# Row sums from the writers of x, squares on ScalarE, in a decoder layer on one core

## Chip, cores and metric

One core of a Trainium2 chip. The metric is the device time of one execution in microseconds (us); of two kernels the one with the smaller median is the faster.

## What is computed

One decoder layer over x, 2048 rows of 256 values (fp32), in three residual steps. Each begins with a layer norm, `(x - mean) * rsqrt(var + 1e-5)`, along the 256 values.

```
x = x + attention(layernorm(x))                 # causal, one head of 256
x = x + rmsnorm(layernorm(x)) @ W_in.T + b_in   # plus a table of patch values, gathered by row
x = x + fp8_ffn(layernorm(x))                   # quantized, 256 x 256, plus bias
```

The patch values come from `ctx_2048`: an rms norm, a gain and a decaying sum along the patches; which patch belongs to a row follows from running sums of `patch_lens`. The output is x.

## The kernel before

The 2048 rows are 16 tiles of 128. A program of steps `(kind, tile, part)` is laid out by `make_plan` (L238): each kind has a due time in the tables at the top of the file (`AT`, `AT_FIRST`, `HEAD`, `TURNS`, `BEHIND`, `FILL`, `SIDE`), in units of its own. `in_order` (L311) sorts the steps for each engine by due time plus that engine's `LAG` for the kind or its class, and then carries out the hand-listed `MOVES`. Every engine runs its list in that fixed order, and the lists meet only through semaphores.

Around 0 to 50 us stand the weights, the first norm (`xstat`, `xroot`, `xn`), the transposes `turn_x`, the projections `proj` and the squares of the patch rows (`square`). From then on the tiles of attention run: `score` (TensorE into a bank S_B, copied by VectorE with its row maximum), `exp` (ScalarE), `turn_p` (transposes into T_B, copied as a high part PT_h by ScalarE, L841, and a low part PT_l by VectorE, L1168), `pv` (TensorE into O_B) and `attn_out` (VectorE writes x, L1209). Well behind them, as `BEHIND` says, come for the same tile `patch` (GpSimd adds the patch rows to x, `add_patches` L645), `turn_y`, `h`, `x2` (VectorE writes x again, L1227), `z` (the third norm, L1117), `bits` (rounding to fp8 on VectorE and GpSimd, `round_rows` L651), `turn_q`, `ffn` and `store`. For the last tile (`TAIL` = 1) patch, rounding and store run on VectorE instead of GpSimd.

The statistics of a row of x are made in all three norms in `row_stats` (L1095): two VectorE instructions, of which the first goes over the 256 values:

```
dve.bn_stats(stats[:, no % 2, :], row).then_inc(stats_ready, 1)
dve.wait_ge(stats_ready, no + 1)
dve.bn_aggr(mv[:, col, :], stats[:, no % 2, :]).then_inc(mv_ready, 1)
```

GpSimd then forms var + eps (`padded_var`, L639) and its power of -0.5 (`rsqrt_of_var`, L718, pow at L727); in the last tile VectorE forms var + eps itself. `patch` waits for the statistics since it overwrites x.

TensorE also runs filler: `FIRST_HOT` small matmuls at the start (L903), and `HOT` of them ahead of a step (`keep_hot`, L905, issued after the wait for the step's bank and before its other waits). They write a bank that the step overwrites.

Of the kernel before, what the change touches and what calls it, by code (L numbers as in the profile page):

```python
# [8 lines left out]
BF16 = mybir.dt.bfloat16  # L9
# [38 lines left out]
AT_FIRST = {'score': [1], 'top': 3, 'exp': [1.5], 'turn_p': [9.8], 'pv': [14.6], 'attn_out': 16.0}  # L48

HEAD = [-89.0, -66.6, -57.3, -54.8, -52.0, -44.8, -33.8, -51.2, -56.2, -47.6, -47.2, -41.8, -30.8, -27.2,  # L50
 -29.3, -28.7, -29.7, -16.0, -14.2, -16.2, -10.3, -48.9, -46.3, -34.6, -26.6, -42.5, -31.5, -6.0,
 -4.6, -1.3, 3.0, 8.4, -26.1, -21.1, -19.2, -15.3]
# [5 lines left out]
        'turn_y': -0.5,  # L58
        'h': -0.3,
        'turn_q': -1.1,  # L60
        'ffn': -1.3},
 'ACT': {'S': 0.2,
# [41 lines left out]
MOVES = {'PE': [[('fold_b', 1, 0), ('xstat', 7, 0)], [('proj', 0, 1), ('proj', 0, 0)],  # L104
        [('proj', 0, 3), ('proj', 0, 2)], [('proj', 1, 0), ('score', 0, 0)],
        [('turn_x', 2, 0), ('proj', 1, 4)], [('xroot', 3, 0), ('ends_limb', 0, 0)],
# [21 lines left out]
        [('pv', 7, 0), ('patch', 4, 0)], [('turn_y', 4, 0), ('ffn', 1, 0)],  # L128
        [('turn_p', 8, 1), ('turn_p', 8, 0)], [('ffn', 2, 0), ('h', 4, 0)],
        [('pv', 8, 0), ('store', 3, 0)], [('turn_p', 8, 2), ('bits', 4, 0)],  # L130
        [('h', 5, 0), ('x2', 5, 0)], [('turn_p', 9, 1), ('turn_p', 9, 0)],
        [('score', 10, 2), ('score', 10, 1)], [('z', 5, 0), ('score', 10, 2)],
        [('gather', 7, 0), ('z', 5, 0)], [('turn_p', 9, 3), ('store', 4, 0)],
        [('pv', 9, 1), ('turn_p', 9, 3)], [('ffn', 4, 0), ('x2', 6, 0)],
        [('h', 6, 0), ('ffn', 4, 0)], [('turn_p', 10, 0), ('exp', 10, 2)],
        [('score', 11, 0), ('gather', 8, 0)], [('score', 11, 1), ('store', 5, 0)],
        [('turn_p', 10, 2), ('pv', 10, 0)], [('h', 7, 0), ('x2', 7, 0)],
        [('pv', 10, 1), ('h', 7, 0)], [('turn_q', 6, 0), ('patch', 8, 0)],
        [('pv', 10, 2), ('top', 11, 0)], [('turn_y', 8, 0), ('store', 6, 0)],
        [('ffn', 6, 0), ('bits', 7, 0)], [('score', 12, 0), ('turn_p', 11, 0)],  # L140
        [('turn_p', 11, 1), ('score', 12, 1)], [('turn_y', 9, 0), ('gather', 10, 0)],
        [('turn_p', 13, 0), ('attn_out', 12, 0)], [('turn_p', 13, 1), ('turn_p', 13, 0)],
        [('h', 11, 0), ('x2', 11, 0)], [('score', 14, 2), ('score', 14, 1)],
        [('pv', 13, 1), ('pv', 13, 0)], [('score', 15, 0), ('store', 10, 0)],
        [('turn_p', 14, 0), ('exp', 14, 2)], [('turn_p', 14, 1), ('h', 12, 0)],
        [('ffn', 11, 0), ('patch', 13, 0)], [('turn_y', 13, 0), ('ffn', 11, 0)],
# [19 lines left out]
 'DVE': [[('xstat', 6, 0), ('xroot', 1, 0)], [('xstat', 7, 0), ('turn_w', 3, 0)],
         [('xstat', 8, 0), ('xn', 6, 0)], [('xstat', 9, 0), ('turn_x', 1, 1)],
         [('proj', 0, 3), ('square', 0, 2)], [('proj', 2, 0), ('blend', 0, 13)],
         [('ends_limb', 0, 0), ('xroot', 3, 0)], [('proj', 2, 3), ('ends_int', 0, 0)],
         [('turn_x', 3, 0), ('exp', 1, 1)], [('top', 2, 0), ('exp', 2, 0)],  # L170
         [('proj', 3, 0), ('top', 2, 0)], [('ends_hot', 0, 0), ('ends_place', 0, 0)],
         [('score', 3, 0), ('turn_p', 1, 0)], [('ends_hot', 0, 1), ('weigh', 0, 3)],
         [('weigh', 0, 7), ('turn_p', 2, 0)], [('proj', 3, 1), ('weigh', 0, 7)],
         [('fix', 0, 2), ('fix', 0, 1)], [('fix', 0, 3), ('ends_index', 0, 0)],
         [('fix', 0, 4), ('proj', 3, 2)], [('top', 3, 0), ('exp', 3, 1)],
         [('attn_out', 1, 0), ('fix', 0, 5)], [('proj', 3, 3), ('fix', 0, 7)],
         [('fix', 0, 9), ('fix', 0, 8)], [('attn_out', 2, 0), ('pv', 2, 0)],
         [('fix', 0, 11), ('fix', 0, 10)], [('weigh', 0, 13), ('turn_p', 3, 0)],
         [('fix', 0, 13), ('quant_k', 0, 0)], [('quant_k', 0, 1), ('score', 5, 1)],
         [('x2', 0, 0), ('pv', 5, 3)], [('attn_out', 5, 0), ('x2', 0, 0)],  # L180
         [('turn_y', 1, 0), ('h', 0, 0)], [('pv', 6, 0), ('turn_p', 6, 1)],
         [('top', 7, 0), ('turn_p', 6, 2)], [('attn_out', 6, 0), ('z', 1, 0)],
         [('score', 8, 0), ('store', 0, 0)], [('z', 2, 0), ('turn_q', 0, 0)],
         [('score', 8, 2), ('score', 8, 1)], [('attn_out', 7, 0), ('bits', 2, 0)],
         [('top', 8, 0), ('exp', 8, 1)], [('score', 9, 1), ('score', 9, 0)],
         [('x2', 4, 0), ('turn_p', 8, 0)], [('score', 9, 3), ('score', 9, 2)],
         [('turn_y', 5, 0), ('ffn', 2, 0)], [('x2', 5, 0), ('turn_q', 3, 0)],
# [28 lines left out]
SIDE = {'square': [0, 10.3],  # L216
 'weigh': [18, 34],
 'blend': [0, 8],
 'fix': [26, 35],
 'quant': [35, 42],  # L220
 'sum': [8.4, 20.1],
 'count': [22.4, 27]}
# [1182 lines left out]
```

## Time and profile before

| what | value |
|---|---|
| median of 3 runs | 214.67 us (214.31 to 214.76) |
| the profiled execution's own time | 213.69 us |
| its span, first to last instruction | 211.9 us |
| granted TensorE clock, mean over the span | 0.978 |
| TensorE busy | 193.9 us, 91% |
| VectorE busy | 165.9 us, 78% |
| GpSimd busy | 136.4 us, 64% |
| ScalarE busy | 110.4 us, 52% |

The profiled execution lies 1.8 us above its span and 1.0 us below the median. Matmuls are pipelined: an engine row shows TensorE busy also where one matmul overlaps the next, so the distance between the starts of two matmuls says how much the first cost, not its duration. "Idle before" in a row is time in which that engine had nothing running, and the name behind it is what ended the wait.

### The profile page before, as it was taken

To read this page: it belongs to the slowest core of one execution; us is meant where nothing else is said; L and a number is where in the kernel's file an instruction comes from. 1 tells how busy PE (TensorE), PEld (TensorE's weight loads), DVE (VectorE), ACT (ScalarE), POOL (GpSimd) and SP (SyncE) were. 2 spreads that over 40 slices of the span, in tenths; PEclk is the share of its full clock that TensorE was granted. 3 is DMA by queue.
4 is the path that set the end of the run, shared out by engine and by line. 5 is a ranking of instruction groups with operands and counts; after the bars stand their busy time and mean duration, and the time that the engine had idled before them with its cause. 6 is when DMAs were issued, how large, how long until landed. Compare 5 with 4: busy or idle time off the path is not lost.

```text
span 211.9 us, 4734 instructions
## 1 busy us (share of the span) xinstructions
PE 193.9 (91%) x1475; PEld 173.0 (82%) x1475; DVE 165.9 (78%) x526; ACT 110.4 (52%) x257; POOL 136.4 (64%) x247
## 2 busy tenths in 40 slices
PE   8979997899999999999999999999999999999511
PEld 8967886788888898898978888989889988999400
DVE  2283774688987987739998989967899999987892
ACT  2356699988734221555342755464537435584311
POOL 8375169999401141335869887579878886877752
PEclk9999999999999999999999999999999999999965
DMA  5999800000003320000001100010111100101101
GB/s 142 310 303 385 234 29 2 3 0 0 3 22 100 115 79 0 25 28 25 25 2 54 50 28 25 25 51 26 51 33 46 49 27 28 50 26 41 36 25 50
DMA packets 12002, 13.50 MB, mean 64 GB/s; under 512 B 2208, under 2 KB 9697, under 8 KB 11979
## 3 DMA queue, kind: packets, MB, share of 16 engines
q1 hardware_dynamic: 10058, 10.84, 16.2%
q0 software_dynamic: 832, 2.10, 3.0%
q10 hardware_dynamic: 1088, 0.27, 0.6%
q8 instruction: 12, 0.20, 0.4%
q14 instruction: 12, 0.09, 0.1%
HBM read 9.47 MB, written 3.74 MB: 62 GB/s over the span
## 4 chain that ended last, share of the span: by engine, by line
PE 79%; ACT 8%; DVE 7%; issue 4%; POOL 1%; ACTq 0%; DVEq 0%; POOLq 0%
PE S_B L912 10%; PE S_B L914 9%; PE S_B L913 9%; PE O_B L912 8%; PE O_B L913 7%; PE O_B L914 7%; PE T_B L1015 7%; PE O_B L903 3%; PE Q_B L1062 2%; PE T_B L908 2%; PE Y_B L912 2%; PE Q_B L1089 2%; PE Y_B L1039 2%; PE Y_B L914 2%; PE Y_B L913 2%
## 5 line engine op out<-in xcount | busy, mean ns | idle before, releaser
L912 PE MATMUL O_B<-V,PT_h 128*128 128x258 f32 x136 | 41.1, 302 | 0.0
L913 PE MATMUL O_B<-V,PT_h 128*128 128x258 f32 x136 | 38.6, 284 | 0.0
L914 PE MATMUL O_B<-V,PT_l 128*128 128x258 f32 x136 | 38.3, 281 | 0.0
L841 ACT ACTIVATE PT_h<-T_B 128x512 fp32r<-128x512 f32 (+3 forms) x40 | 21.3, 533 | 28.6 <-PE T_B L1015 28.1
L912 PE MATMUL S_B<-XT_h,GT_h 128*128 128x512 f32 (+3 forms) x80 | 31.0, 388 | 0.0
L859 ACT ACTIVATE SC<-SC,nmax 128x512 f32<-128x512 f32 (+3 forms) x40 | 24.9, 654 | 9.0 <-DVE top L1200 9.0
L914 PE MATMUL S_B<-XT_h,GT_l 128*128 128x512 f32 (+3 forms) x80 | 29.2, 366 | 0.0
L913 PE MATMUL S_B<-XT_l,GT_h 128*128 128x512 f32 (+3 forms) x80 | 29.1, 364 | 0.0
L1168 DVE TENSOR_TENSOR PT_l<-T_B,PT_h 128x512 fp32r<-128x512 f32 (+3 forms) x40 | 24.0, 602 | 6.2 <-ACT PT_h L841 6.0
L1192 DVE TENSOR_SCALAR_CACHE_REDUCE SC<-S_B,row_term 128x512 f32<-128x512 f32 (+3 forms) x40 | 26.4, 667 | 3.0 <-PE S_B L1007 1.5
L642 POOL TENSOR_SCALAR ve<-mv 128x1 f32<-128x1 f32 (+1 forms) x34 | 6.5, 190 | 33.9 <-DVE mv L1100 32.2
L1098 DVE BATCH_NORM_STATS2 stats<-X 128x6 f32<-128x256 f32 x48 | 20.3, 422 | 8.6 <-DMA X<-in_x_dram 7.5
L912 PEld LDWEIGHTS O_B<-V,PT_h 128*128 128x128 f32 x136 | 25.7, 189 | 1.0 <-DVE PT_l L1168 0.5
L914 PEld LDWEIGHTS O_B<-V,PT_l 128*128 128x128 f32 x136 | 26.0, 191 | 0.0
L913 PEld LDWEIGHTS O_B<-V,PT_h 128*128 128x128 f32 x136 | 25.8, 190 | 0.1
L727 POOL TENSOR_TENSOR rs<-ve,neg_half 128x1 f32<-128x1 f32 (+1 forms) x36 | 22.4, 621 | 2.9
L1015 PE MATMUL T_B<-identf,SC 128*128 128x128 f32 x136 | 20.5, 274 | 0.3 <-ACT SC L859 0.2
L790 POOL DMA_INDIRECT CT<-patch_table,plug x16 | 17.6, 1102 | 3.0 <-issue 2.7
L914 PEld LDWEIGHTS S_B<-XT_h,GT_l 128*128 128x128 f32 x80 | 15.1, 188 | 2.4
L1015 PEld LDWEIGHTS T_B<-identf,SC 128*128 128x128 f32 x136 | 15.5, 140 | 1.5 <-ACT SC L859 0.4
L913 PEld LDWEIGHTS S_B<-XT_l,GT_h 128*128 128x128 f32 x80 | 15.2, 190 | 1.6
L912 PEld LDWEIGHTS S_B<-XT_h,GT_h 128*128 128x128 f32 x80 | 15.1, 189 | 1.6
(193 smaller groups left out, 511.8 us busy)
## 6 DMA issues: line engine op xcount, KB each, us to landing
CT<-in_ctx_dram SPq DMA_DIRECT2D x12, 256.0 KB, 10.2
out_dram<-X SPq DMA_DIRECT2D x16, 128.0 KB
X<-in_x_dram SPq DMA_DIRECT2D x3, 512.0 KB, 7.9
patch_table<-CT SPq DMA_DIRECT2D x13, 115.0 KB
X<-in_x_dram SPq DMA_DIRECT2D x4, 128.0 KB, 2.8
SC<-in_L_attn_Wq_dram ACTq DMA_DIRECT2D x1, 256.0 KB, 4.7
SC<-in_L_attn_Wk_dram SPq DMA_DIRECT2D x1, 256.0 KB, 4.8
SC<-in_L_attn_Wv_dram SPq DMA_DIRECT2D x1, 256.0 KB, 5.1
```

What stands on the lines that cost most here:

```text
L642: eng.tensor_scalar(ve[:, s], mv[:, s, 1], mul, add, ALU.mult, ALU.add).then_inc(ve_tail if in_tail(st) else ve_ready, 1)
L727: pool.tensor_tensor(rs[:, s], ve[:, s], neg_half[:, 0:n], ALU.pow).then_inc(rs_ready, 1)
L790: pool.indirect_dma_start(GB[:, a, :], None, table[:, :], bass.IndirectOffsetOnAxis(plug[:, t:t + 1].bitcast(mybir.dt.uint32), 0), bounds_ ...
L841: act.activation(PT_h[:, k % PT_SLOTS, 0:w], T_B[n % T_BANKS][:, 0:w], ACT.Copy).then_inc(t_high, 1)
L859: act.activation(part, part, ACT.Exp, scale=SCALE, bias=nmax[:, a % 2:a % 2 + 1]).then_inc(probs_ready, 1)
L912: pe.matmul(ps, st_h, mv_h, start=first, stop=False)
L913: pe.matmul(ps, st_h, mv_l, start=False, stop=False)
L914: return pe.matmul(ps, st_l, mv_h, start=False, stop=last)
L1015: mm = pe.transpose(ps[:, u * P:(u + 1) * P], SC[:, a % 2, k:k + P], identf[:, :])
L1098: dve.bn_stats(stats[:, no % 2, :], row).then_inc(stats_ready, 1)
L1168: dve.tensor_tensor(PT_l[:, k, 0:w], T_B[n % T_BANKS][:, 0:w], PT_h[:, k, 0:w].bitcast(F32), ALU.subtract).then_inc(t_freed, 1)
L1192: dve.tensor_scalar(SC[:, a % 2, b * 512:b * 512 + w], S_B[n % S_BANKS][:, 0:w], row_term[:, t:t + 1], None, ALU.add, ALU.max, accum_out=c ...
```

## The change

The two later norms no longer use `row_stats`. The instruction that writes x in `attn_out` and in `x2` also puts out the sum of each row (`accum_out`). A new ScalarE step of the same name computes `(256 x - sum)` squared and accumulates it into `mv`, so that `mv` holds 256 cubed times the variance. The factor for var + eps is divided by 256 cubed. For the third norm the mean itself is formed from the sum (`row_mean`), on GpSimd ahead of var + eps, on VectorE in the last tile. `patch` waits for the ScalarE step, and `z` waits for the mean too. The first norm (`xstat`) is as before.

```diff
+        xsum = sb("xsum", [P, 3 * TILES])
+        junk = sb("junk", [P, D], BF16)
...
         def padded_var(eng, st, mul, add):
             s = norm_cols(st)
-            eng.wait_ge(mv_ready, stats_of(st))
+            if st[0] == "xroot":
+                eng.wait_ge(mv_ready, stats_of(st))
+            else:
+                eng.wait_ge(var_ready, var_no[st] + 1)
+                mul = mul / D ** 3
...
+        def row_mean(eng, st):
+            c = norm_cols(st).start
+            eng.wait_ge(x2_ready, st[1] + 1)
+            eng.tensor_scalar(mv[:, c, 0:1], xsum[:, c:c + 1], 1.0 / D, 0.0, ALU.mult, ALU.add).then_inc(mean_ready, 1)
...
                 elif kind == "x2":
+                    if not in_tail(st):
+                        row_mean(pool, st)
                     rsqrt_of_var(st, 1.0, LN_EPS)
...
                 elif kind == "patch" and a < TILES - TAIL:
-                    pool.wait_ge(mv_ready, stats_of(("attn_out", a, 0)))
+                    pool.wait_ge(var_ready, var_no[("attn_out", a, 0)] + 1)
                     add_patches(pool, a)
...
+                elif kind in ("attn_out", "x2"):
+                    c = norm_cols(st).start
+                    act.wait_ge(x1_ready if kind == "attn_out" else x2_ready, a + 1)
+                    if var_no[st] >= 1:
+                        act.wait_ge(var_ready, var_no[st])
+                    act.activation(junk[:, :], X[:, ORDER[a], :], ACT.Square, scale=-float(D), bias=xsum[:, c:c + 1],
+                                   accum_out=mv[:, c, 1:2]).then_inc(var_ready, 1)
...
                     dve.scalar_tensor_tensor(X[:, t, :], O_B[:, 0:D], rl[:, a % 2:a % 2 + 1], X[:, t, :],
-                                             ALU.mult, ALU.add).then_inc(x1_ready, 1)
-                    dve.wait_ge(x1_ready, a + 1)
-                    row_stats(st, X[:, t, :], norm_cols(st).start)
+                                             ALU.mult, ALU.add,
+                                             accum_out=xsum[:, TILES + a:TILES + a + 1]).then_inc(x1_ready, 1)
...
                     dve.scalar_tensor_tensor(X[:, t, :], Y_B[:, 0:D], rs[:, s1:s1 + 1], X[:, t, :],
-                                             ALU.mult, ALU.add).then_inc(x2_ready, 1)
-                    dve.wait_ge(x2_ready, a + 1)
-                    row_stats(st, X[:, t, :], norm_cols(st).start)
+                                             ALU.mult, ALU.add,
+                                             accum_out=xsum[:, 2 * TILES + a:2 * TILES + a + 1]).then_inc(x2_ready, 1)
                     if in_tail(st):
+                        row_mean(dve, st)
                         padded_var(dve, st, 1.0, LN_EPS)
...
                     dve.wait_ge(rs_ready, norm_no[("x2", a, 0)] + 1)
+                    dve.wait_ge(mean_ready, a + 1)
```

In the last tile VectorE also waits for `var_ready` ahead of its own `add_patches`.

Besides this, the tables that set the orders are other ones. `LAG` is looked up by the kind first and then by its class. `MOVES` and the due times differ in many places; as the lists come out, most steps keep their neighbours, and those that move pass one to five others. On TensorE `fold_b 0` now stands behind `turn_w 3` and `turn_x 0` instead of ahead of them, `centre` stands ahead of `turn_x 1` instead of behind it, and in the attention part it is mostly `turn_p`, `turn_y`, `score` and `pv` steps that change places with a neighbour. On ScalarE each new step stands a few places behind the step of its name on VectorE; at the end of its list stand `turn_y 14, attn_out 15, x2 14, turn_y 15, turn_q 13, ffn 13, z 14, x2 15, turn_q 14`. VectorE keeps its last order: `attn_out 15, x2 14, turn_y 15, z 14, x2 15, bits 14, z 15`.

The filler:

```diff
-FIRST_HOT = 84
+FIRST_HOT = 74
...
- 'turn_w': [0, 0, 0, 45],
+ 'turn_w': [0, 2, 0, 49],
  'centre': [0],
- 'turn_x': [15, 8, 5, 0],
- 'proj': [0, 0, 1, 0],
- 'score': [15, 15, 4, 1, 0, 0, 0, 0, 0, 0, 0, 0, 0, 0, 0, 0],
- 'turn_p': [0, 17, 0, 4, 0, 0, 0, 0, 0, 0, 1, 1, 0, 2, 2, 0]}
+ 'turn_x': [19, 8, 5, 0],
+ 'proj': [8, 1, 7, 0],
+ 'score': [12, 31, 0, 0, 0, 0, 0, 4, 0, 0, 0, 2, 2, 0, 0, 0],
+ 'turn_p': [0, 17, 0, 0, 0, 0, 0, 0, 0, 0, 0, 1, 0, 9, 2, 0]}
```

## Rows read from the trace of the kernel before

**Rows 1.** The page: the chain of work that ended last, by engine.
```profile
PE 79%; ACT 8%; DVE 7%; issue 4%; POOL 1%; ACTq 0%; DVEq 0%; POOLq 0%
```

**Rows 2.** Busy us by stretch: length, PE, PEld, DVE, ACT, POOL, then clock, DMA, GB/s.
```profile
50.00:100.00 50.00, 49.38 (x345) 43.66 (x344) 40.08 (x124) 21.89 (x53) 15.95 (x29) 1.00 0.12 39
100.00:197.00 97.00, 96.27 (x713) 87.35 (x712) 86.20 (x283) 50.20 (x105) 77.49 (x124) 1.00 0.11 37
197.00:212.00 15.00, 3.99 (x23) 1.90 (x21) 10.04 (x32) 3.51 (x8) 7.42 (x13) 0.68 0.10 35
```

**Rows 3.** TensorE in order of time, 105 to 125 us: start, us, instruction.
```profile
110.81 0.39 PE L912 MATMUL Y_B<-WT_h,YT_h 128*128 128x256 f32 x1 [0.44 <-DVE YT_l L1217]
...
118.62 1.26 PE L1015 MATMUL T_B<-identf,SC 128*128 128x128 f32 x8
```

**Rows 4.** TensorE in order of time, 164 to 169 us.
```profile
168.35 0.28 PE L908 MATMUL T_B<-onesb 128*128 128x128 bf16 x2
168.86 0.65 PE L1015 MATMUL T_B<-identf,SC 128*128 128x128 f32 x4 [0.23 <-ACT SC L859]
```

**Rows 5.** Groups of instructions, shapes apart: xcount, busy us, mean ns, idle before.
```profile
L1192 DVE TENSOR_SCALAR_CACHE_REDUCE SC<-S_B,row_term 128x512 f32<-128x512 f32 x28 | 20.8, 747 | 1.5 <-PE S_B L914 1.2
...
L1098 DVE BATCH_NORM_STATS2 stats<-X 128x6 f32<-128x256 f32 x48 | 20.3, 422 | 8.6 <-DMA X<-in_x_dram 7.5
...
L1100 DVE BATCH_NORM_AGGREGATE mv<-stats 128x2 f32<-128x6 f32 x48 | 8.8, 182 | 1.6
...
L1227 DVE SCALAR_TENSOR_TENSOR X<-Y_B,rs,X 128x256 f32<-128x256 f32 x16 | 7.7, 480 | 0.9 <-PE Y_B L914 0.8
L896 ACT ACTIVATE CT<-CT,scl 128x256 f32<-128x256 bf16 x15 | 7.6, 505 | 3.2 <-DVE CT L1117 3.0
...
L642 POOL TENSOR_SCALAR ve<-mv 128x1 f32<-128x1 f32 x30 | 5.7, 189 | 31.9 <-DVE mv L1100 30.2
...
L883 ACT ACTIVATE Q_B<-CT 128x512 f32<-128x512 f32 x7 | 4.3, 610 | 0.0
...
L1192 DVE DVE_READ_ACCUMULATOR SC<-S_B,row_term 128x1 f32 x40 | 3.3, 83 | 0.0
...
L883 ACT ACTIVATION_READ_ACCUMULATOR Q_B<-CT 128x1 f32 x7 | 1.5, 208 | 0.0
...
L830 ACT ACT_TABLE_LOAD x1 | 1.3, 1283 | 2.9 <-issue 2.9
```

**Rows 6.** Waits of ScalarE, 100 to 197 us: total us, times, longest.
```profile
ACT PT_h L841 <- PE T_B L1015: 15.0, 14, 3.7
```

**Rows 7.** ScalarE in order of time, 8 to 15 us.
```profile
11.68 0.47 ACT L821 ACTIVATE GW<-T_B,cols 128x256 f32<-128x256 f32 x1 [0.15 <-PE T_B L959]
```

**Rows 8.** TensorE in order of time, 10 to 48 us.
```profile
18.01 0.47 PE L912 MATMUL S_B<-XT_h,WT_h 128*128 128x512 f32 x1 [0.49 <-DVE WT_l L1155]
...
37.91 0.50 PE L912 MATMUL S_B<-XT_h,WT_h 128*128 128x512 f32 x1 [1.36 <-DVE XT_l L1163]
...
41.63 1.01 PE L908 MATMUL S_B<-onesb 128*128 128x128 bf16 x15
42.45 0.47 PE L912 MATMUL S_B<-XT_h,GT_h 128*128 128x512 f32 x1
...
45.19 0.39 PE L912 MATMUL S_B<-WV_h,XT_h 128*128 128x258 f32 x1
```

**Rows 9.** VectorE in order of time, 186 to 212 us.
```profile
196.79 0.48 DVE L1209 SCALAR_TENSOR_TENSOR X<-O_B,rl,X 128x256 f32<-128x256 f32 x1
...
198.10 0.48 DVE L1227 SCALAR_TENSOR_TENSOR X<-Y_B,rs,X 128x256 f32<-128x256 f32 x1
...
201.09 0.48 DVE L1227 SCALAR_TENSOR_TENSOR X<-Y_B,rs,X 128x256 f32<-128x256 f32 x1
...
202.29 0.15 DVE L642 TENSOR_SCALAR ve<-mv 128x1 f32<-128x1 f32 x1
```

**Rows 10.** GpSimd in order of time, 186 to 212 us.
```profile
202.52 0.55 POOL L727 TENSOR_TENSOR rs<-ve,neg_half 128x1 f32<-128x1 f32 x1
```

More of the change, by code:

```diff
@@ L133 @@
[L133 to L146, printed above, removed]
@@ L147 @@
-        [('pv', 14, 0), ('turn_y', 13, 0)], [('turn_p', 14, 2), ('exp', 15, 3)],
-        [('turn_p', 15, 0), ('turn_p', 14, 2)], [('turn_p', 15, 1), ('pv', 14, 2)],
+        [('turn_x', 3, 1), ('turn_x', 3, 0)], [('proj', 3, 0), ('score', 2, 0)],
+        [('turn_p', 1, 0), ('proj', 3, 0)], [('fix', 0, 0), ('top', 2, 0)],
+        [('score', 3, 0), ('weigh', 0, 1)], [('turn_p', 1, 1), ('score', 3, 0)],
+        [('score', 3, 1), ('turn_p', 1, 1)], [('proj', 3, 1), ('score', 3, 1)],
+        [('turn_p', 2, 0), ('weigh', 0, 6)], [('fix', 0, 2), ('fix', 0, 1)],
@@ new lines @@
+        [('fix', 0, 3), ('proj', 3, 3)], [('fix', 0, 4), ('fix', 0, 3)],
+        [('weigh', 0, 8), ('fix', 0, 4)], [('weigh', 0, 11), ('weigh', 0, 10)],
+        [('pv', 2, 0), ('fix', 0, 6)], [('weigh', 0, 12), ('fix', 0, 7)],
+        [('turn_p', 3, 0), ('weigh', 0, 12)], [('turn_p', 3, 1), ('fix', 0, 8)],
+        [('exp', 4, 0), ('score', 4, 0)], [('fix', 0, 12), ('fix', 0, 11)],
+        [('score', 5, 0), ('quant_k', 0, 0)], [('quant_k', 0, 1), ('fix', 0, 13)],
+        [('turn_p', 4, 0), ('proj', 3, 4)], [('pv', 3, 1), ('proj', 3, 5)],
@@ new lines @@
+        [('turn_p', 6, 2), ('pv', 6, 0)], [('turn_p', 6, 3), ('turn_p', 6, 2)],
+        [('turn_y', 1, 0), ('patch', 2, 0)], [('pv', 6, 1), ('gather', 3, 0)],
+        [('pv', 6, 2), ('h', 1, 0)], [('turn_y', 2, 0), ('z', 0, 0)],
+        [('turn_p', 7, 0), ('h', 2, 0)], [('turn_y', 3, 0), ('gather', 4, 0)],
+        [('score', 8, 2), ('score', 8, 1)], [('turn_q', 1, 0), ('patch', 4, 0)],
+        [('score', 9, 0), ('attn_out', 7, 0)], [('score', 9, 1), ('exp', 8, 2)],
+        [('x2', 4, 0), ('score', 9, 1)], [('h', 4, 0), ('store', 2, 0)],
@@ new lines @@
+        [('turn_y', 9, 0), ('gather', 10, 0)], [('turn_p', 12, 2), ('pv', 12, 0)],
+        [('ffn', 8, 0), ('h', 10, 0)], [('turn_p', 13, 0), ('attn_out', 12, 0)],
+        [('turn_p', 13, 1), ('turn_p', 13, 0)], [('h', 11, 0), ('x2', 11, 0)],
+        [('score', 14, 0), ('store', 9, 0)], [('score', 14, 2), ('score', 14, 1)],
+        [('pv', 13, 1), ('pv', 13, 0)], [('score', 15, 0), ('turn_q', 10, 0)],
+        [('turn_p', 14, 0), ('exp', 14, 2)], [('score', 15, 3), ('turn_q', 11, 0)],
+        [('turn_p', 14, 1), ('score', 15, 3)], [('ffn', 11, 0), ('patch', 13, 0)],
@@ L218 @@
  'blend': [0, 8],
[L219 to L222, printed above, removed]
+ 'fix': [26, 36],
+ 'quant': [34, 41],
+ 'sum': [8.4, 20.9],
+ 'count': [22.6, 27]}
 TAIL = 1
@@ L313, in in_order @@
     lag = LAG[eng]
-    steps = [step for _, step in sorted(plan, key=lambda p: p[0] + lag.get(CLASS.get(p[1][0], p[1][0]), 0))]
+    steps = [step for _, step in sorted(plan, key=lambda p: p[0] + lag.get(p[1][0], lag.get(CLASS.get(p[1][0]), 0)))]
     for step, behind in MOVES[eng]:
```

204 lines of the change are left out of this document (110 added, 94 removed), and 3 rows, old and new, of the table MOVES.

## The prediction

> **What bounds the kernel now.** I read the chain of work that ended last first: 79% of it is TensorE [rows 1]. The table by stretches says where: from 100 to 197 us TensorE is busy 96.27 of 97 us and from 50 to 100 us 49.38 of 50, all at the full clock; after 197 us it is busy 3.99 of 15 [rows 2]. So there are three parts: a head with waits, a middle that is full of matmuls, and a tail of about 15 us in which one tile after another passes through all engines. What an edit takes from VectorE is worth only what TensorE waits for VectorE in the middle, and VectorE is at 86.20 of 97 us there [rows 2]: busy, not full.
>
> Then I read TensorE's own rows for such waits. At 110.81 it stands 0.44 us for YT_l, a VectorE step that had queued behind others [rows 3]. At 118.62 eight transposes take 1.26 us, where four take 0.65 at 168.86 and two of these groups overlap to some 0.9 [rows 3, 4]: a wait of some 0.4 us for an exp that waited for a maximum made on VectorE. At 168.35 two fillers and a wait of 0.23 lie ahead of the transposes, 0.5 us in all, again for an exp [rows 4]. Two smaller places of this kind are some 0.3 us each by the same reading. The sum is 1.9 us, at five places; with the finest gaps I put the ceiling at 2.4 us. More than that no relief of VectorE can give, however much work goes away.
>
> **The change part by part.**
>
> VectorE. Of 48 `bn_stats` at 422 ns and 48 `bn_aggr` at 182 ns, 32 pairs go: 32 x 0.604 = 19.3 us [rows 5]. The two writers of x now put out a sum; the only accumulator read of VectorE costs 83 ns [rows 5], so 32 x 0.083 = 2.7 us come back. Net 16.6 us of VectorE's 165.9, and each tile's x is followed by the next step 0.5 us earlier. Of the ceiling I count the wait for YT_l whole (0.44) and of the other 2.0 us a half: 1.4 us. The ends of the range are 0 (every wait moves to a new place) and 2.4.
>
> ScalarE. 32 squares come in. The trace has none of this form. The nearest: from SBUF to SBUF with 256 columns 505 ns, and the accumulator read behind the patch squares 208 ns [rows 5]. Taken 0.505 + 0.208, less some 0.09 of overlap with it, 0.62 us from start to statistic; bounds 0.5 and 0.82 (the 512-column square, 610 ns, plus its read [rows 5]). In all some 32 x 0.62 = 20 us, and ScalarE stands at 50.20 of 97 us in the middle [rows 2], so it has room on average. There is one table load in the whole trace [rows 5], though exps and the patch squares alternate around 40 us; a switch of tables is excluded. But its list is in order, and the new step waits for x: behind it queue PT_h copies, exps and YT_h, and TensorE waits for these. I charge 0.2 us for that (bounds 0 and 2.5, see the rivals).
>
> GpSimd. 15 small `row_mean` at 189 ns, 2.8 us [rows 5]; it is at 77.49 of 97 us [rows 2], and the mean is formed while ScalarE squares. Its var + eps now waits for ScalarE instead of VectorE; rounding, patches and the gathers queue behind. These run many steps ahead of need (`BEHIND`), so 0 in the middle, and if that cover were gone, up to 0.2 us per tile. `z` waits for the mean, which comes ahead of the power it waited for anyway: 0. SP's queue is not touched, its stores follow x as before: 0. `junk` is written by ScalarE alone, each after the last: 0.
>
> Orders in the head. `fold_b 0` leaves the place ahead of `turn_w 3`. Behind that step ScalarE's copy at 11.68 waited 0.15 us for TensorE [rows 7]; that wait goes: -0.15 (0 to -0.3). `turn_x 1` now stands behind `centre`; it waits for the copy of `turn_w 2`, and its 8 fillers come after that wait: +0.1 (-0.1 to +0.4).
>
> Filler. One costs (42.45 - 41.63) / 15 = 0.055 us of TensorE [rows 8]. Those put ahead of a wait cost nothing: the 8 at `proj 0` (0.49 us waited at 18.01) and 6 more at `proj 2` (1.36 us at 37.91) [rows 8], those at the start and at `turn_w` and `turn_x 0`, where the first rows of x are still on their way, and 7 more at `turn_p 13`, where 0.5 us are waited now [rows 4]. On the path lie `score 0` -3, `score 1` +16, `score 2` and `3` -5, `turn_p 3` -4, later scores +8, and two of one each that cancel: +12, or 0.66 us, less what was waited between `score 1` and the projection at 45.19, some 0.25 us [rows 8]: +0.4. Bounds: 0 (they all fall into new waits) and +0.9.
>
> Tail. For the last tile the norm lies on the path twice. From the write of x at 196.79 to the next VectorE step on the path, 198.10, are 1.31 us now [rows 9], through x (0.48), stats, aggr and var + eps. New: 0.48 + 0.08 for the sum, 0.05 to ScalarE, 0.62 there, 0.08 back and 0.11 for var + eps: 1.42, so +0.11. `x2 14` then puts out a sum ahead of the transposes (+0.08). The second time: from 201.09 to the start of the power at 202.52 are 1.43 us [rows 9, 10], new 1.54: +0.11. In sum +0.3; bounds 0 (VectorE is relieved here too) and +0.9 (a square ahead of YT_h).
>
> **Sum.** -1.4 + 0.2 - 0.15 + 0.1 + 0.4 + 0.3 = -0.55 us, against the profiled execution's 213.69: 213.1. That execution lies 1.0 below the median, so on the median's scale 214.67 - 0.55 = 214.1.
>
> **The rivals.**
>
> *Full relief.* The fillers were set for waits that the new orders have, and all 2.4 us go: -2.4 - 0.15 + 0.1 + 0.3 = -2.15, or 212.5. For it: 16.6 us less on the second busiest engine. Against it: two of the waits are short hops through three engines, which no free VectorE removes.
>
> *ScalarE's queue becomes the wait (the slower side).* Place: `turn_p` in the middle. A square that waits for x or runs ahead of PT_h holds the copy by up to 0.5 us. Before 14 of the 27 PT_h copies of that stretch ScalarE itself waited for TensorE, 15.0 us in all [rows 6]; there nothing is lost. The other 13 had no slack shown. If five of them reach TensorE at 0.5 us each, 2.5 us come in place of the 0.2: -0.55 + 2.3 = +1.75, or 216.4. It decides from about 0.75 us, where it eats the gain. Against it: TensorE has two T_B banks and three PT slots, so one late copy is mostly covered.
>
> *TensorE alone is the bound.* All waits move, no relief, the costs stay: 0.2 - 0.15 + 0.1 + 0.4 + 0.3 = +0.85, or 215.5.
>
> *The sum costs VectorE a second pass over its ports.* The writer of x reads x from SBUF and O_B or Y_B from PSUM; the accumulating instruction in the trace reads one tensor. If accumulation with two tensors ran at half rate, each writer would take its streaming part once more: (747 - 480) ns for 256 columns = 0.27 us [rows 5], 32 x 0.27 = 8.5 us. Half of the relief goes (+0.7) and three writers in the tail cost 0.27 each (+0.8): 215.6. The Trainium skill, Vector Engine (DVE) Microarchitecture Reference, section Points that are easy to get wrong, says that this shape with two sources in SBUF that aren't bf16 halves its throughput, as no port is left for the accumulator. Here only one of the two is in SBUF, and no row of before accumulates in this form.
>
> That the change doesn't do what it says is hardly open: the two `bn` instructions are gone from the later norms by the text.
>
> **How the numbers follow.** Forecast 0.47, its own range 213.3 to 214.9; full relief 0.15; ScalarE's queue 0.15; no relief 0.13; half rate 0.05; the rest spread over both sides. What a measurement of this kernel can tell from no change is about 0.2%, 0.43 us. The forecast lies just beyond it, so I split its 0.47 into 0.29 faster and 0.18 the same. Faster: 0.29 + 0.15 + 0.02 = 0.46. Same: 0.18 + 0.03 (from no relief) + 0.01 = 0.22. Slower: 0.15 + 0.10 + 0.05 + 0.02 = 0.32. The range leaves out the outer parts of the first two rivals: 212.6 to 216.0.
>
> **What would show it.** Right: in the new profile 16 pairs of `bn` remain; the writers of x at 480 to 490 ns with reads of 83; squares near 0.5 us; VectorE's busy time lower by 15 to 18 us, ScalarE's higher by 16 to 23; TensorE's waits from 50 to 197 us down by more than 1 us; from the last `pv` to the end 0.2 to 0.5 us more. Wrong: writers at 0.75 us (half rate); PT_h or YT_h behind a square with TensorE waiting for them, over 0.75 us in sum (ScalarE's queue); TensorE's gaps in the middle as large as before (no relief); the first attention tiles more than 0.5 us later than now, which would be the head or the fillers.

## The result

The median of 20 executions is 213.32 us (212.73 to 214.10) beside 214.63 for the kernel before on the same chip (20 executions, 213.53 to 214.90): a ratio of 0.9946 [0.9934, 0.9958], or 1.2 us less (0.9 to 1.4). It was forecast as 214.1 in 212.6 to 216.0: faster, inside the range, by about twice what the sum said. Ratios, here and below, are taken from executions in the faster of the two states that a kernel shows, this kernel's and the kernel before's on one chip, so they can't be rebuilt from the medians to the last digit.

### The profile page after: what moved, and what is told of

It reads as the page before. It is cut to its first block, busy times and chain, and to the rows that moved or that the text cites. A ratio compares the mean times of both kernels' runs of the same rounds, so it can differ in the third digit from the quotient of the medians.

```text
span 211.2 us, 4893 instructions
## 1 busy us (share of the span) xinstructions
PE 195.1 (92%) x1506; PEld 174.8 (83%) x1506; DVE 148.4 (70%) x495; ACT 127.0 (60%) x321; POOL 139.8 (66%) x262
## 3 DMA queue, kind: packets, MB, share of 16 engines
HBM read 9.47 MB, written 3.74 MB: 63 GB/s over the span
## 4 chain that ended last, share of the span: by engine, by line
PE 70%; POOL 4%; ACT 3%; issue 3%; DVE 2%; DMA 2%; POOLq 0%; ACTq 0%; DVEq 0%
PE S_B L954 9%; PE S_B L956 9%; PE S_B L955 9%; PE O_B L954 7%; PE O_B L955 7%; PE O_B L956 7%; PE T_B L1057 6%; PE Q_B L1104 2%; DMA CT<-patch_table,plug 2%; PE Y_B L1081 2%; PE Q_B L1131 2%; PE Y_B L1131 2%; PE Y_B L954 1%; PE Y_B L955 1%; PE Y_B L956 1%
## 5 line engine op out<-in xcount | busy, mean ns | idle before, releaser
L900 ACT ACTIVATE junk<-X,xsum 128x256 bf16<-128x256 f32 x32 | 16.2, 507 | 16.6 <-DVE X L1251 10.0
```

Of the source, the lines that this page charges most:

```text
L900: act.activation(junk[:, :], X[:, ORDER[a], :], ACT.Square, scale=-float(D), bias=xsum[:, c:c + 1], accum_out=mv[:, c, 1:2]).then_inc(var_ ...
```

## The profile after

The page: span, busy time of each engine, and the chain that ended last by engine.

```profile
span 211.2 us, 4893 instructions
...
PE 195.1 (92%) x1506; PEld 174.8 (83%) x1506; DVE 148.4 (70%) x495; ACT 127.0 (60%) x321; POOL 139.8 (66%) x262
...
PE 70%; POOL 4%; ACT 3%; issue 3%; DVE 2%; DMA 2%; POOLq 0%; ACTq 0%; DVEq 0%
```

VectorE has 17.5 us less work (165.9 to 148.4), ScalarE 16.6 more (110.4 to 127.0), GpSimd 3.4 more. The groups of instructions of the changed parts, shapes apart:

```profile
L900 ACT ACTIVATE junk<-X,xsum 128x256 bf16<-128x256 f32 x32 | 16.2, 507 | 16.6 <-DVE X L1251 10.0 <-DVE X L1269 6.1
L1251 DVE SCALAR_TENSOR_TENSOR X<-O_B,rl,X 128x256 f32<-128x256 f32 x16 | 7.8, 484 | 0.6
L1269 DVE SCALAR_TENSOR_TENSOR X<-Y_B,rs,X 128x256 f32<-128x256 f32 x16 | 7.7, 483 | 3.9 <-PE Y_B L956 3.4 <-POOL X L682 0.2
L1140 DVE BATCH_NORM_STATS2 stats<-X 128x6 f32<-128x256 f32 x16 | 6.6, 414 | 7.3 <-DMA X<-in_x_dram 7.3
L900 ACT ACTIVATION_READ_ACCUMULATOR junk<-X,xsum 128x1 f32 x32 | 6.0, 188 | 0.0
L1251 DVE DVE_READ_ACCUMULATOR X<-O_B,rl,X 128x1 f32 x16 | 1.3, 84 | 0.0
```

The writer of `x2` that was 480 ns [rows 5] is 483 with a sum, that of `attn_out` is 484 with it: the rival of half rate is out. That rival was drawn from the Trainium skill, Vector Engine (DVE) Microarchitecture Reference, section Points that are easy to get wrong, on two sources in SBUF that aren't bf16; here one of the two is in PSUM, and at 484 and 483 ns no halving shows.

Busy time by stretch, in the columns of [rows 2]:

```profile
50.00:100.00 50.00, 49.50 (x346) 43.45 (x345) 36.46 (x116) 25.66 (x67) 16.68 (x29) 1.00 0.13 42
100.00:197.00 97.00, 96.28 (x723) 88.08 (x721) 74.59 (x261) 61.60 (x151) 80.48 (x138) 1.00 0.11 37
197.00:212.00 15.00, 3.74 (x21) 1.77 (x20) 8.10 (x28) 4.96 (x14) 6.97 (x13) 0.62 0.08 26
```

TensorE's busy time in the middle is what it was (96.27, now 96.28 of 97 us). It does 723 matmuls there in place of 713 [rows 2], but the ten more are filler: of all rows that read `onesb`, the filler's tile, there were 6 from 100 to 197 us and are 16 now. Before, then after:

```profile
100.00:197.00 97.00, 1.02 (x6) 0.42 (x6) 0.00 (x0) 1.00 0.11 37
100.00:197.00 97.00, 1.73 (x16) 1.11 (x16) 0.00 (x0) 1.00 0.11 37
```

So this table doesn't show the gain. Of the larger waits of before the one for YT_l [rows 3] is gone; TensorE after, in order of time:

```profile
111.22 0.36 PE L954 MATMUL Y_B<-WT_h,YT_h 128*128 128x256 f32 x1
```

Yet the waits that the profile lists for TensorE from 50 to 197 us sum to 1.2 us before and 1.1 after. The prediction's sign of relief, more than 1 us less of them, did not come.

**Where the time went, in three parts.** Two instants cut the span into parts that can be compared between kernels: the start of the first transposes of x, and the first `rl`, VectorE's reciprocal ahead of `attn_out 0`. VectorE in order of time, the kernel before:

```profile
50.93 0.17 DVE L1204 RECIPROCAL rl<-O_B 128x1 f32<-128x1 f32 x1
...
196.59 0.17 DVE L1204 RECIPROCAL rl<-O_B 128x1 f32<-128x1 f32 x1 [0.31 <-PE O_B L914]
...
209.39 0.42 DVE L672 TENSOR_TENSOR X<-X,CT 128x256 f32<-128x256 f32 x1
```

and after:

```profile
51.33 0.16 DVE L1246 RECIPROCAL rl<-O_B 128x1 f32<-128x1 f32 x1
...
195.96 0.16 DVE L1246 RECIPROCAL rl<-O_B 128x1 f32<-128x1 f32 x1
...
196.16 0.49 DVE L1251 SCALAR_TENSOR_TENSOR X<-O_B,rl,X 128x256 f32<-128x256 f32 x1
...
197.43 0.48 DVE L1269 SCALAR_TENSOR_TENSOR X<-Y_B,rs,X 128x256 f32<-128x256 f32 x1
...
200.42 0.48 DVE L1269 SCALAR_TENSOR_TENSOR X<-Y_B,rs,X 128x256 f32<-128x256 f32 x1
...
208.69 0.43 DVE L705 TENSOR_TENSOR X<-X,CT 128x256 f32<-128x256 f32 x1
```

- Middle, first to last `rl`: 145.66 us before, 144.63 after, -1.03. Busy time in these two stretches, before and after:

```profile
50.93:196.59 145.66, 144.31 (x1047) 129.79 (x1046) 124.97 (x404) 71.76 (x157) 92.19 (x150) 1.00 0.12 38
51.33:195.96 144.63, 143.55 (x1052) 129.68 (x1051) 109.18 (x373) 86.36 (x215) 94.86 (x164) 1.00 0.12 38
```

  TensorE's idle time falls by 0.27 us (1.35 to 1.08) and its busy time by 0.76, with nine more fillers in it. Rows of matmuls overlap, so a small wait hides inside their durations.
- Tail, last `rl` to the end of the last write of x: 13.22 before, 13.16 after, -0.06. The two hops of [rows 9, 10] are 197.43 - 196.16 = 1.27 (1.31 before) and 201.81 - 200.42 = 1.39 to the power (1.43 before). ScalarE in the first hop, and GpSimd at the end of the second:

```profile
196.69 0.51 ACT L900 ACTIVATE junk<-X,xsum 128x256 bf16<-128x256 f32 x1 [1.10 <-DVE X L1251]
197.10 0.18 ACT L900 ACTIVATION_READ_ACCUMULATOR junk<-X,xsum 128x1 f32 x1
```

```profile
201.81 0.55 POOL L760 TENSOR_TENSOR rs<-ve,neg_half 128x1 f32<-128x1 f32 x1
```

- Head, up to the first `rl`: 50.93 before, 51.33 after, +0.40. It begins earlier, `turn_x 0` at 12.60 in place of 12.78, and is 0.58 longer from there (38.15, now 38.73). TensorE before:

```profile
12.78 1.20 PE L976 MATMUL T_B<-identf,XN 128*128 128x128 f32 x8 [0.30 <-ACT XN L830]
```

These two profiled executions differ by 0.35 us only (213.69, 213.34), the medians by 1.3. The profile of before came from one of its quickest executions. A second profile of its head, from the tenth experiment, which is the same program up to `turn_x 0`, shows what differs. TensorE in order of time:

```profile
8.52 1.00 PE L946 MATMUL O_B<-cols,SC 128*128 128x1 f32 x8
9.38 2.67 PE L908 MATMUL T_B<-onesb 128*128 128x128 bf16 x45
11.89 0.61 PE L959 MATMUL T_B<-identf,SC 128*128 128x128 f32 x4
12.34 1.00 PE L908 MATMUL T_B<-onesb 128*128 128x128 bf16 x15
13.64 0.63 PE L976 MATMUL T_B<-identf,XN 128*128 128x128 f32 x4 [0.30 <-ACT XN L830]
```

The first row is `fold_b 0`. Here it begins at 8.52, and behind it the 45 fillers of `turn_w 3`, its transposes and, through ScalarE's queue, `turn_x 0` all come 0.86 us later than in the first profile. `fold_b` itself is late because the opening filler lasts longer, 7.62 us in place of 6.52 for the same 84 matmuls. TensorE in order of time, the kernel before and then the tenth experiment:

```profile
1.06 6.52 PE L903 MATMUL O_B<-onesb 128*128 128x128 bf16 x84 [1.06 <-POOL onesb L678]
1.06 7.62 PE L903 MATMUL O_B<-onesb 128*128 128x128 bf16 x84 [1.06 <-POOL onesb L678]
```

From 5 to 6 us TensorE does 22 of them in the first and 12 in the second, with the granted clock given as 1.00 in both; what sets the moment at which they become faster no run shows. After the change `fold_b` stands behind `turn_w 3` and the first part of `turn_x 0`:

```profile
7.57 2.90 PE L950 MATMUL T_B<-onesb 128*128 128x128 bf16 x49
10.45 0.63 PE L1001 MATMUL T_B<-identf,SC 128*128 128x128 f32 x4
10.91 1.22 PE L950 MATMUL T_B<-onesb 128*128 128x128 bf16 x19
12.60 0.63 PE L1018 MATMUL T_B<-identf,XN 128*128 128x128 f32 x4 [0.46 <-ACT XN L865]
```

In four profiles with the old orders `turn_x 0` starts at 12.67 to 13.64 (mean 13.03), in nine with the new ones at 12.23 to 13.30 (mean 12.67; e11, which has no filler there, is not counted). With the old orders it starts 5.12 to 5.14 us after `fold_b 0` in all four, so it hangs on the opening filler; with the new ones 4.49 to 6.32 after the filler of `turn_w 3`, and there TensorE mostly waits for ScalarE's XN. The means differ by some 0.4 us, but four of the nine (mean 12.47) ran on another chip than the experiments with the old orders. On one chip they are 12.90 in four and 13.11 in three, 0.2 apart. So moving `fold_b` is worth 0.2 to 0.4 us at a spread of the same size, and that isn't clear of chance.

## The experiments

Times of the whole kernel vary by the head's start, as just shown. So beside each median stands the stretch "first `rl` to the end of the last write of x" from its profile, which leaves the head out: 158.88 us before, 157.79 after. It is one execution each. Ratios are to the kernel before; a difference to the changed kernel is worked out from two such ratios and is uncertain by some 0.5 us.

| kernel | median, us | ratio | first rl to end, us |
|---|---|---|---|
| the change | 213.32 | 0.9946 [0.9934, 0.9958] | 157.79 |
| e1 new operations, old orders | 217.49 | 1.0136 [1.0116, 1.0157] | 162.45 |
| e2 old operations, new orders | 215.89 | 1.0059 [1.0040, 1.0079] | 160.70 |
| e3 dead statistics on VectorE | 216.41 | 1.0092 [1.0065, 1.0120] | 161.08 |
| e4 dead squares on ScalarE | 215.14 | 1.0045 [1.0021, 1.0069] | 158.74 |
| e5 filler of before | 212.25 | 0.9922 [0.9896, 0.9948] | 157.47 |
| e6 no filler at scores and turn_p | 211.59 | 0.9889 [0.9861, 0.9918] | 156.29 |
| e7 third norm by bn | 214.59 | 1.0019 [0.9998, 1.0041] | 159.45 |
| e8 last tile by bn | 213.34 | 0.9960 [0.9941, 0.9979] | 158.14 |
| e9 e1 with z later | 217.11 | 1.0114 [1.0091, 1.0138] | 162.28 |
| e10 before, no filler at scores and turn_p | 213.70 | 0.9972 [0.9958, 0.9985] | 158.01 |
| e11 no filler after the start | 212.10 | 0.9888 [0.9868, 0.9908] | 157.34 |
| e12 second norm by bn | 214.84 | 1.0020 [1.0001, 1.0039] | 158.90 |

**e1: the new operations in the old orders.** The code of the change with all tables of before, filler included; the new ScalarE steps are placed by the change's lag of 2 alone.

```diff
 LAG = {
...
+ 'ACT': {'attn_out': 2,
+         'x2': 2,
+         'S': 0.2,
```

> The operations of the change with the orders and fillers of before (the new ScalarE steps stand at the place that the change gives them relative to their due time, +2). Theory R (the gain is VectorE's relief in the middle): -0.8 to -1.3 us against before, about 213.3 to 213.9, since the relief needs no new order. Rival O (the gain is the new orders and fillers): within 0.4 us of before, 214.3 to 215.0.

217.49, 1.4% slower than before and 1.9% than the change. From the first `rl` on it takes 3.6 us more than the kernel before, though VectorE has 15.8 us less to do (150.1 in place of 165.9). Busy time by stretch:

```profile
100.00:197.00 97.00, 93.00 (x686) 84.39 (x687) 73.90 (x253) 60.12 (x147) 77.12 (x134) 1.00 0.11 35
```

TensorE stands 4 of 97 us. Two of the places, in TensorE's rows:

```profile
156.60 0.41 PE L1064 MATMUL Y_B<-identf,X 128*128 128x128 f32 x2 [1.20 <-DVE X L1252]
...
179.34 0.28 PE L1080 MATMUL Q_B<-identb,CT 128*128 128x128 bf16 x2 [1.35 <-POOL CT L677]
```

ScalarE ahead of the first of them:

```profile
151.80 0.51 ACT L883 ACTIVATE junk<-X,xsum 128x256 bf16<-128x256 f32 x1 [1.03 <-DVE X L1234]
152.71 0.57 ACT L859 ACTIVATE PT_h<-T_B 128x512 fp32r<-128x512 f32 x1
...
156.49 0.51 ACT L883 ACTIVATE junk<-X,xsum 128x256 bf16<-128x256 f32 x1 [3.20 <-DVE X L1252]
```

and VectorE there, where a copy waits for the one of ScalarE:

```profile
149.89 0.82 DVE L1142 TENSOR_SCALAR CT<-X,mv,rs 128x256 bf16<-128x256 f32 x1 [2.56 <-POOL rs L743]
...
153.31 0.69 DVE L1193 TENSOR_TENSOR PT_l<-T_B,PT_h 128x512 fp32r<-128x512 f32 x1 [1.21 <-ACT PT_h L859]
```

The reader is to see a queue with a head: ScalarE stands 1.03 us with a square whose x isn't there, the PT_h copy is behind it, VectorE's PT_l behind that. And VectorE stands 2.56 us in `z` for the power, which now has ScalarE's square ahead of it. So the new operations, with their squares at this place, need another order, and the order was costed at nothing. Another place for the squares in the old orders wasn't tried.

**e2: the old operations in the new orders.** The tables of the change, filler included, and the code of before.

```diff
-        stat_no = {st: n for n, st in enumerate(st for st in PLANS["DVE"] if st[0] == "xstat")}
-        var_no = {st: n for n, st in enumerate(st for st in PLANS["ACT"] if st[0] in ("attn_out", "x2"))}
+        stat_no = {st: n for n, st in enumerate(st for st in PLANS["DVE"] if st[0] in ("xstat", "attn_out", "x2"))}
```

> The operations of before (bn_stats and bn_aggr in all norms) with the orders and fillers of the change. Theory R: slower than before by 0.3 to 1 us (the head's +0.4 us stays, nothing is relieved), 215.0 to 215.7. Rival O: -0.8 to -1.3 us, 213.3 to 213.9.

0.6% slower than before. The orders alone bring nothing, as the theory of relief had it, though the loss of 1.3 us lies above its 0.3 to 1 us; they fit the new operations only. With e1 that gives four corners: operations alone +1.36%, orders alone +0.59%, both -0.54%. If the two were independent, both would be +1.95%; 2.5%, or 5.3 us, is their interaction. It isn't the filler, which belongs to the tables too: with the old filler the new operations in the new orders are at 0.9922 (e5).

**e3: the statistics put back as dead work.** Behind each of the two writers VectorE again runs the pair of before, into a tile that nothing reads.

```diff
+            def dead_stats(row):
+                no = dead[0]
+                dead[0] += 1
+                dve.bn_stats(stats2[:, no % 2, :], row).then_inc(dead_ready, 1)
+                dve.wait_ge(dead_ready, no + 1)
+                dve.bn_aggr(mv2[:, no, :], stats2[:, no % 2, :])
...
+                    dve.wait_ge(x1_ready, a + 1)
+                    dead_stats(X[:, t, :])
```

> The changed kernel, with a pair of bn_stats and bn_aggr back behind every writer of x, whose result nobody reads: VectorE has its 19.3 us of work again, the statistics still go over ScalarE. Theory R: the whole gain goes, +1.3 to +2.0 us against the change (214.6 to 215.3). If VectorE's load is not what counts (rival O): +0.3 us or less.

1.0092 / 0.9946 is +1.5%, 3.1 us over the change, and 3.29 us from the first `rl` to the end: more than the 1.3 to 2.0 expected. Of the 3.29, 2.58 lie between the first and the last `rl` (147.21 in place of 144.63) and 0.71 in the tail. The ceiling of 2.4 us was for the middle, so 2.58 in one profile neither keeps it nor clearly breaks it; the 1.4 charged was too little. The page's tables say where to look: busy time by stretch, and below it two of TensorE's four listed waits from 50 to 198 us (total, times, longest).

```profile
100.00:197.00 97.00, 95.72 (x710) 86.64 (x709) 84.81 (x300) 61.13 (x149) 78.53 (x136) 1.00 0.10 34
```

```profile
PE Y_B L1084 <- DVE X L1284: 0.8, 1, 0.8
...
PE O_B L957 <- DVE PT_l L1223: 0.3, 1, 0.3
```

TensorE's busy time falls by only 0.56 us in this stretch, but it does 13 matmuls fewer, with 16 of filler as in the change; at some 0.136 us each (50 to 197 us of the change: 145.78 us busy over 1069 rows) that is 1.8 us. The listed waits come to 1.7 us, 0.6 more than after the change, for 2.58 us of lost time: the list shows less than a quarter of it. The tail runs from the last `rl` at 198.46 to the end at 212.33, 13.87 us.

e3 also differs from e2 in one thing only: the statistics go over ScalarE instead of being used from VectorE. It is 0.7 us longer by the ratios (1.0092, 1.0059; not clear of noise) and 0.38 by the stretch. That is what the squares, the sums and the means cost net under the same load of VectorE.

**e4: more work on ScalarE.** Behind each square a second one of a constant row tile, 32 x 402 ns and a read of the accumulator each, is waited for by nothing but its successor. ScalarE is busy 138.6 us in place of 127.0.

```diff
+                    if var_no[st] >= 1:
+                        act.wait_ge(dead_sq, var_no[st])
+                    act.activation(junk2[:, :], ginit_b[:, :], ACT.Square,
+                                   accum_out=mv3[:, var_no[st]:var_no[st] + 1]).then_inc(dead_sq, 1)
```

> The changed kernel, with a second square of 256 columns of a constant tile behind each new one, into places nobody reads: 32 x 0.5 to 0.6 = some 18 us more on ScalarE. If ScalarE's queue is slack, as the forecast took it (0.2 us for the first 20 us): +0.2 to +0.6 us against the change. Rival (ScalarE's queue already delays PT_h): +1.5 us or more.

By the ratios it is 1.0% above the change, some 2.1 us, which is the rival's side; by the profile 0.95 us from the first `rl` on, between the two expectations, and of the rest 0.70 is a late `turn_x 0` (13.30), not reached by the edit. The group of the dead squares:

```profile
L907 ACT ACTIVATE junk<-ginit_b 128x256 bf16<-128x256 f32 x32 | 12.9, 402 | 0.0
```

Between 1 and 2 us for 11.6 us of work, where the change brought 16.6: ScalarE isn't full, yet its load isn't free. Which of the two measures is the better one isn't settled.

**e7 and e12: half the change each.** In e7 the third norm, in e12 the second, goes back to VectorE's pair.

```diff
+        def by_bn(st):
+            return st[0] == "x2"
...
-            if st[0] == "xroot":
+            if st[0] == "xroot" or by_bn(st):
...
+                    if by_bn(st):
+                        dve.wait_ge(x2_ready, a + 1)
+                        row_stats(st, X[:, t, :], norm_cols(st).start)
```

> The changed kernel, with the norm behind x2 by bn_stats and bn_aggr again (no sum, no square and no row_mean for it); the norm behind attn_out stays with ScalarE. If VectorE's load counts evenly (the dead statistics cost 3 us for 19 us of VectorE): half of it, +0.8 to +1.8 us against the change. Rival (the hop over ScalarE costs as much as the load saved for this norm): within 0.5 us.

> The changed kernel, with the norm behind attn_out by bn_stats and bn_aggr again; the norm behind x2 stays with ScalarE. The other half took +1.6 us. If VectorE's load counts evenly: +1.2 to +2.0 us against the change, and the two halves add up to the 3.1 us of the dead statistics. Rival (only the norm behind x2 pays, since its statistic is needed soon and this one is needed late): within 0.5 us.

Each is 0.7% above the change, 1.6 us; from the first `rl` on 1.66 and 1.11 us (1.16 and 1.09 of it in the middle). Both halves put back at once are e2: 2.4 us above the change by the ratios, 2.91 by the stretch, beside 3.2 and 2.77 for the sum of the halves. By the stretch the two halves add up; by the ratios the gap of 0.8 us isn't clear of noise. So within the new orders moving one norm of one tile is worth some 0.1 us (2.4 to 3.2 us over 32), for 0.604 us of VectorE's work less.

**e8: the last tile as before.**

```diff
+        def by_bn(st):
+            return st[0] in ("attn_out", "x2") and st[1] >= TILES - TAIL
```

> The changed kernel, with both norms of the last tile alone by bn_stats and bn_aggr. As the prediction costed the tail (+0.2 us of its +0.3 for the two hops): -0.2 us against the change, hardly to be told apart. By the traces, where the two hops take 1.27 and 1.39 us against 1.31 and 1.43: 0 to +0.1 us; in this run's own trace the two stretches are 1.31 and 1.43 us long again.

0.9960 [0.9941, 0.9979] beside 0.9946: no gain, and 0.35 us more from the first `rl` on, of which 0.29 in the tail. Its hops are 1.31 and 1.43, those of before. So the new path of the norm in the tail is 0.04 shorter a hop, not 0.11 longer.

**e5: the filler of before.** An extract; the counts of `turn_w`, `turn_x` and `proj` go back too.

```diff
-FIRST_HOT = 74
+FIRST_HOT = 84
...
- 'score': [12, 31, 0, 0, 0, 0, 0, 4, 0, 0, 0, 2, 2, 0, 0, 0],
- 'turn_p': [0, 17, 0, 0, 0, 0, 0, 0, 0, 0, 0, 1, 0, 9, 2, 0]}
+ 'score': [15, 15, 4, 1, 0, 0, 0, 0, 0, 0, 0, 0, 0, 0, 0, 0],
+ 'turn_p': [0, 17, 0, 4, 0, 0, 0, 0, 0, 0, 1, 1, 0, 2, 2, 0]}
```

> The changed kernel with the filler counts of before (84 at the start; 15 instead of 31 ahead of score 1, and so on). As the prediction costed them (12 more on the path, +0.4 us net of waits): -0.3 to -0.7 us against the change. Rival (the added fillers stand in time that TensorE waits anyway): within 0.3 us of the change.

0.5 us below the change, uncertain by as much; the sum had charged 0.4 for the new filler. In its profile 0.3 us lie between `turn_x 0` and the first `rl` (38.44 in place of 38.73) and 0.3 behind.

**e6 and e11: less filler than either kernel.** e6 sets the rows `score` and `turn_p` to zero (80 fewer), e11 `turn_x` and `proj` too.

```diff
- 'score': [12, 31, 0, 0, 0, 0, 0, 4, 0, 0, 0, 2, 2, 0, 0, 0],
- 'turn_p': [0, 17, 0, 0, 0, 0, 0, 0, 0, 0, 0, 1, 0, 9, 2, 0]}
+ 'score': [0] * 16,
+ 'turn_p': [0] * 16}
```

> The changed kernel without any filler from score 0 on (80 fewer, 4.4 us of TensorE at 0.055 us each). If fillers ahead of score 0, score 1 and turn_p 1 are on the path, as the prediction took them: up to -3 us against the change, about 210.5 to 212. Rival (the head is set by ScalarE's squares and copies, so that the time of the fillers turns into waits): within 0.6 us of the change.

> The changed kernel with filler only at the start and at turn_w: without the 80 late ones and also without the 32 at turn_x and the 16 at proj. If those 48 stand in waits of the head, as the prediction took them, and the clock stays at its upper level: within 0.4 us of the run without the late ones (211.6). Rival (without them TensorE's granted clock falls in the head): +1 us or more against it, and a granted clock of 0.5 in the rows of the head.

e6 takes 211.59 us, 1.1% below the kernel before and 1.2 us (uncertain by 0.6) below the change: it beats both. 80 x 0.055 = 4.4 us of filler give 1.2, between the two expectations; the rest turned into waits for other engines. By the profiles the 43 fillers at `score 0` and `score 1` give 0.3 us (from `turn_x 0` to the first `rl` 38.47 in place of 38.73), and the 37 behind the first `rl` 1.5 us (156.29 in place of 157.79). At `score 1`, where 31 fillers ran, TensorE of e6 now waits for the copy of V:

```profile
43.45 0.39 PE L954 MATMUL S_B<-XT_h,GT_h 128*128 128x256 f32 x1 [0.41 <-DVE V L1222]
```

e11 gives nothing beyond e6, as expected if these 48 stand in waits. Its busy time and clock from 36 to 50 us:

```profile
36.00:50.00 14.00, 11.78 (x76) 10.01 (x74) 10.52 (x40) 12.42 (x40) 12.52 (x26) 1.00 0.00 0
```

**e10: the same in the kernel before.** Its 62 fillers at `score` and `turn_p` are left out.

```diff
- 'score': [15, 15, 4, 1, 0, 0, 0, 0, 0, 0, 0, 0, 0, 0, 0, 0],
- 'turn_p': [0, 17, 0, 4, 0, 0, 0, 0, 0, 0, 1, 1, 0, 2, 2, 0]}
+ 'score': [0] * 16,
+ 'turn_p': [0] * 16}
```

> The kernel before, without any filler from score 0 on (62 fewer, 3.4 us of TensorE's time). If fillers cost the same in either kernel: -1.0 to -1.5 us against before, so that the changed kernel without them stays 1 to 1.5 us ahead. Rival (in the old orders these fillers stood in waits): within 0.4 us of before.

0.6 us below the kernel before, from 3.4 us of filler, between the two expectations. From `turn_x 0` to the first `rl` its head takes 38.17 us, with the filler 38.15: there the filler stood in waits. With neither kernel carrying it the change is worth 0.9889 against 0.9972, 0.8% or 1.8 us, perhaps more than the 1.2 us of the pair as it stands; the 0.6 between them is no larger than its uncertainty.

**e9: e1 with z later.** e1's VectorE stood for the power in `z` (4.7 us in five waits from 100 to 197 us). Was that what held it back?

```diff
-         'z': -1.7,
+         'z': -0.7,
```

> The new operations with the old orders (217.5 us), and z moved later in VectorE's list alone, by one unit of due time (LAG of z -0.7 instead of -1.7), which lets one or two copies or score steps go ahead of it. Theory H (the old orders lose by the longer way of the statistic over ScalarE: VectorE stands 4.7 us at z for the power of GpSimd, and what queues behind holds TensorE): -1 to -2.5 us against the new operations with the old orders. Rival (ScalarE standing for x and holding PT_h, or GpSimd's own list, is the loss): within 0.6 us of it.

The waits in `z` fell from 4.7 to 1.0 us, and the time hardly moved: 1.0114 [1.0091, 1.0138] beside e1's 1.0136 [1.0116, 1.0157], 0.2 us less from the first `rl` on. That theory fell. Waits of VectorE from 100 to 197 us, in e9:

```profile
DVE PT_l L1193 <- ACT PT_h L859: 8.4, 11, 1.7
```

In the kernel before VectorE waited for PT_h 1.3 us in three waits over the same stretch, after the change 5.4 in seven, in e1 7.4 in ten. What remains as an explanation is the queue on ScalarE with squares placed too early, and GpSimd's rounding behind them (the 1.35 us at 179.34); no run was aimed at either. How the 3 us divide between these two wasn't told apart.

## Why the prediction was right, and where it was wrong

**That VectorE's relief is where the gain comes from: right, in the new orders only.** e3 puts the work back and loses 3.1 us, e7 and e12 1.6 each, and the orders without the operations are slower than before (e2). In the old orders the same relief brought no gain (e1).

**The relief at 1.4 of a ceiling of 2.4: mis-sized.** In the new orders the pairs are worth 3.1 us, 2.6 of it in the middle and 0.7 in the tail (e3). The step was to read their worth from TensorE's visible waits in the old orders ("more than that no relief of VectorE can give"). Whether 2.4 was a true ceiling stays open, but as a way to a price it misled, and 1.1 us of it (two smaller places, the finest gaps) stood on no row: between the kernel before and the change the listed waits moved by 0.1 us, and e3's by 0.6 where 2.58 us were lost. The rest lies in waits too short to stand out between overlapping matmuls.

**The orders of the middle at nothing: wrong, the step that failed.** With their filler they are worth 4.1 us to the new operations (1.0136 to 0.9946; the middle alone 148.76 to 144.63) and cost 1.3 to the old ones. Had the sum been made by parts, the operations alone would have stood at a gain; they were a loss of 2.9 us. The forecast came out near by luck, since two errors have opposite signs. From before to the change by way of e2 and e3, the tables cost 1.3 us where the sum had 0.35 for head orders and filler and nothing for the middle, the path over ScalarE costs 0.7, and the relief gives 3.1 where 1.4 was charged: -1.2 in all.

**ScalarE's queue at 0.2, as a rival at 2.5: mis-sized.** The rival's mechanism is real: e1's trace shows it at the place named, a square that waits for x ahead of PT_h. How much of e1's loss it makes isn't known. In the change as it stands it is mostly avoided by the orders: TensorE's list of waits after it names no PT_h. e4's 1 to 2 us are the price of a further load. What the new path itself costs net is e3 against e2, 0.4 to 0.7 us, so 0.2 was low, though the difference isn't clear of noise.

**Filler +0.4: right in size, not in place.** e5 measures 0.5. But the sum laid the cost at `score 1` in the head, and there all 43 fillers of `score 0` and `score 1` are worth 0.3 us (e6). The middle's changes of filler, which nearly cancel in the sum (-5, -4, +8), are worth another 0.3 (e5).

**Head orders -0.05: half right.** `fold_b` was read from one profile, whose wait was 0.15 [rows 7]. A second profile of the same head has it at 0.68, and over all profiles `turn_x 0` starts 0.2 to 0.4 us earlier. From there to the first `rl` the new orders take 38.44 with the old filler, where the old ones took 38.15 (38.14 and 38.15 in e1 and e9, which share this head): +0.3 for `turn_x 1` and its neighbours, where +0.1 was charged.

**Tail +0.3: wrong by size and sign, -0.06.** A hop is 1.27 where 1.42 was worked out. ScalarE's part was nearly right, 0.59 (196.69 to 197.28) for 0.62. But the square starts 0.04 us after the write's end, where 0.13 was charged for the sum's read and the way, and from its read's end to the next write are 0.15 in place of 0.19.

**The comparison of scales.** The profile of before lay 1.0 us below its median, and the sum was moved to the median's scale as it stood. That is allowed only if the change leaves alone what makes the two differ. Here a good part of that was, by the second profile, the late start of `turn_x 0`, which moving `fold_b` touches. Terms after the fact: head start -0.2 to -0.4, rest of the head +0.6, middle -1.0, tail -0.1, in all -0.7 to -0.9 beside the measured -1.2 (-0.9 to -1.4). The 0.3 to 0.5 that is left is within what single profiles vary by.

## What to carry to other kernels

In a program whose engines run fixed lists, an operation moved from one engine to another has no price of its own; price it together with the order that it will run in, and test the four corners (operations and orders, old and new) before believing either part. Put removed work back as dead work to learn what it is worth, rather than adding up the visible waits: they showed 0.6 of 2.6 us here. Before two counts of matmuls are compared, take the filler out of both. And take the filler out once more after each such change, since what it covered may be gone: here a version with less of it beat the kernel before by 1.1% and the change by 0.6%.

## What the runs showed of the hardware

A sum put out by a writer with one source in PSUM cost at most 3 ns (480 and 483), and the 84 ns read behind it did not hold ScalarE's square, which starts 0.04 us after the write's end; ScalarE's 188 ns read overlaps as well: after the change the square at 196.69 lasts to 197.20, and its read starts at 197.10.

The granted clock did not need the filler behind the start. In e11, which keeps the filler at the start and at `turn_w`, TensorE was busy 11.78 of 14 us from 36 to 50 us with the clock granted at 1.00, that is 2.4 GHz, as it was with 12.98 after the change. In the change's tail, where TensorE is busy 3.74 of 15 us, it falls to 0.62.
